# q and k parts copied straight into the stacks inside SBUF, in place of a round trip through DRAM

### Which function is being tuned?

```python
qkv = x @ qkv_w.T + qkv_b                      # x: (8, 512, 128)
q, k, v = heads(qkv)                           # 16 heads of 8
attn = einsum('bhnd,bhmd->bhnm', q, k) * SCALE + alibi
attn = where(rel > 0 or |rel| >= 32, -inf, attn)
x = layernorm(x + softmax(attn) @ v @ proj_w.T + proj_b)
gates, idx = top_k(sigmoid(x @ gate_w + gate_b), 2)
x = layernorm(x + shared_mlp(x) + sum(gates * expert_mlp(x)[idx]))
```

### What does the change do?

`q_dram` and `k_dram` go, with the step `store_parts` and its semaphore. `stack` now waits for the last part itself and issues 18 transfers from `parts` to the stacks, one for each block of 8 partitions of either stack. The order of the sync engine's other transfers stays. ScalarE's first part of the next batch now waits for the stack transfers, which read `parts`, in place of the DRAM stores.

```diff
-        PARTS_OUT = 16 * 3
-        STACK = 16 * 2 * PARTS
+        STACK = 16 * 2 * PARTS * PARTS
...
-            def store_parts(b):
-                if not is_first(b):
-                    sp.wait_ge(stack_in, STACK * b)
-                    apart(sp)
+            def stack(b):
+
                 sp.wait_ge(part2_done, b + 1)
-                apart(sp)
-                for dram, n in ((q_dram, PARTS), (k_dram[0:PARTS], PARTS), (k_dram[PARTS:], PARTS - 1)):
-                    sp.dma_start(dram.rearrange("n p t -> p n t"), parts[:, 0:n, 0 if dram is q_dram else 1, :])\
-                        .then_inc(parts_out, 16)
-
-            def stack(b):
-
-                sp.wait_ge(parts_out, PARTS_OUT * b + PARTS_OUT)
                 apart(sp)
                 if not is_first(b):
                     sp.wait_ge(sc_mm, 4 * b)
                     apart(sp)
-                one = PARTS * HD
-                q_rows, k_rows = (dram.rearrange("n (d h) t -> (n d) (h t)", h=H) for dram in (q_dram, k_dram))
                 for n in range(PARTS):
-
-                    for dst, src in ((q_stack, q_rows[0:one, :]), (k_stack, k_rows[n * HD:n * HD + one, :])):
-                        sp.dma_start(dst[n * one:(n + 1) * one, :, :].rearrange("p h t -> p (h t)"), src)\
+                    for m in range(PARTS):
+                        row = (n * PARTS + m) * HD
+                        sp.dma_start(q_stack[row:row + HD, :, :], parts[:, m, 0, :]).then_inc(stack_in, 16)
+                        sp.dma_start(k_stack[row:row + HD, :, :], parts[:, (n + m) % PARTS, 1, :])\
                             .then_inc(stack_in, 16)
...
             with sp.Fori(1, B - 3) as i:
                 spread_gates(i)
-                store_parts(i + 2)
                 load_xt(i + 3)
                 stack(i + 2)
                 store(i - 1)
                 load_x(i + 3)
...
                         if not first_pre:
-                            act.wait_ge(parts_out, PARTS_OUT * bp)
+                            act.wait_ge(stack_in, STACK * bp)
                         act.activation(parts[:, 0], qk[:, :, :], ACT.Copy).then_inc(part0_done, 1)
```

More of the change, by code:

```diff
@@ L96, in build @@
     gates_dram = nc.dram_tensor("gates_scratch", [E, N], F32, kind="Internal").ap()
-    q_dram = nc.dram_tensor("q_parts", [PARTS, HD * H, N], BF16, kind="Internal").ap()
-    k_dram = nc.dram_tensor("k_parts", [2 * PARTS - 1, HD * H, N], BF16, kind="Internal").ap()
     ctx = ExitStack()
@@ L198, in build @@
         part0_done, part1_done, part2_done = sem("part0_done"), sem("part1_done"), sem("part2_done")
-        parts_out = sem("parts_out")
         stack_in = sem("stack_in")
@@ L344, in stack @@
                     apart(sp)
-                one = PARTS * HD
-                q_rows, k_rows = (dram.rearrange("n (d h) t -> (n d) (h t)", h=H) for dram in (q_dram, k_dram))
                 for n in range(PARTS):
-                    for dst, src in ((q_stack, q_rows[0:one, :]), (k_stack, k_rows[n * HD:n * HD + one, :])):
-                        sp.dma_start(dst[n * one:(n + 1) * one, :, :].rearrange("p h t -> p (h t)"), src)\
+                    for m in range(PARTS):
+                        row = (n * PARTS + m) * HD
+                        sp.dma_start(q_stack[row:row + HD, :, :], parts[:, m, 0, :]).then_inc(stack_in, 16)
+                        sp.dma_start(k_stack[row:row + HD, :, :], parts[:, (n + m) % PARTS, 1, :])\
                             .then_inc(stack_in, 16)
-            store_parts(0)
             load_xt(1)
@@ L356, in _ @@
             load_x(1)
-            store_parts(1)
             load_xt(2)
@@ L361, in _ @@
             spread_gates(0)
-            store_parts(2)
             load_xt(3)
@@ L373, in _ @@
             spread_gates(B - 3)
-            store_parts(B - 1)
             stack(B - 1)
```

### What does the profiler show before the change?

How to read it: one execution, slowest core, us unless ns; L and a number is a source line. 1 busy time by engine, 2 the same in 40 slices (tenths; PEclk the granted TensorE clock), 3 DMA queues, 4 the chain that set the end, 5 groups by cost and what they waited for, 6 DMA issues and landing times.

```text
span 479.9 us, 13505 instructions
## 1 busy us (share of the span) xinstructions
PE 343.9 (72%) x5352; PEld 268.7 (56%) x5352; DVE 316.9 (66%) x700; ACT 179.0 (37%) x380; POOL 233.7 (49%) x187
## 2 busy tenths in 40 slices
PE   4113563998399777998499949985798767985883
PEld 1003452577267664777377737774576646773572
DVE  0203533985679684987589767978498759776672
ACT  3603224442436153444344353525262533331231
POOL 3303821465627661576436652757158623463082
PEclk9565585899789995999699978998699959997998
DMA  6681175077702982097606870398109720800350
GB/s 194 207 168 34 62 184 111 1 159 204 168 5 59 243 177 75 3 211 198 138 0 142 228 180 0 83 238 172 56 10 255 157 63 5 177 5 20 76 120 27
DMA packets 32029, 55.34 MB, mean 115 GB/s; under 512 B 2880, under 2 KB 20096, under 8 KB 30848
## 3 DMA queue, kind: packets, MB, share of 16 engines
q1 hardware_dynamic: 32000, 54.93, 47.5%
HBM read 44.17 MB, written 10.75 MB: 114 GB/s over the span
## 4 chain that ended last, share of the span: by engine, by line
DMA 39%; DVE 19%; PE 15%; issue 10%; POOL 9%; SPq 5%; ACT 3%; DVEq 0%; POOLq 0%; ACTq 0%
DMA k_stack<-k_parts 25%; DMA k_parts<-parts 14%; PE pd L740 5%; POOL parts L429 4%; SPq L350 3%; DVE ga L617 3%; DVE pt L649 2%; POOL sf L414 2%; DVE sf L639 2%; SPq L335 2%; PE sc L796 2%; POOL p_prev L421 1%; DVE mx L643 1%; DVE y L688 1%; PE m L708 1%
## 5 line engine op out<-in xcount | busy, mean ns | idle before, releaser
L434 POOL TENSOR_TENSOR hid<-hid,gate_rows 128x512 f32<-128x512 f32 x64 | 80.7, 1274 | 48.6 <-DMA gate_rows<-gates_scratch 34.9
L468 ACT ACTIVATE th<-pg 128x512 f32<-128x512 f32 (+1 forms) x72 | 42.9, 596 | 129.2 <-PE pg L710 129.2
L815 PE MATMUL bank<-vbd,p_own 128*32 128x36 f32 x1024 | 62.0, 206 | 26.6 <-POOL p_prev L421 18.1
L414 POOL TENSOR_TENSOR sf<-sf,mx 128x512 f32<-128x512 f32 x32 | 33.5, 1047 | 95.2 <-DVE mx L643 95.2
L815 PEld LDWEIGHTS bank<-vbd,p_own 128*32 128x32 f32 x1024 | 58.2, 116 | 35.5 <-issue 35.4
L421 POOL TENSOR_TENSOR p_prev<-pt,alibi_prev 128x512 f32<-128x512 f32 x32 | 56.2, 1756 | 41.4 <-DVE pt L649 41.4
L740 PEld LDWEIGHTS pd<-wd,hid 128*128 128x128 f32 x512 | 69.2, 207 | 8.9 <-issue 4.3
L740 PE MATMUL pd<-wd,hid 128*128 128x128 f32 x512 | 71.0, 291 | 1.2 <-POOL hid L434 1.2
L819 PE MATMUL bank<-vbd,p_prev 128*32 128x36 f32 x960 | 60.4, 203 | 0.0
L624 DVE SCALAR_TENSOR_TENSOR hid<-ga,pu 128x512 f32<-128x512 f32 (+1 forms) x72 | 49.1, 682 | 15.1 <-PE pu L710 14.1
L819 PEld LDWEIGHTS bank<-vbd,p_prev 128*32 128x32 f32 x960 | 57.1, 117 | 0.0
(11 more groups left out here) (97 smaller groups left out, 643.3 us busy)
## 6 DMA issues: line engine op xcount, KB each, us to landing
gate_rows<-gates_scratch SPq DMA_DIRECT2D x32, 512.0 KB, 8.1
q_stack<-q_parts SPq DMA_DIRECT2D x24, 384.0 KB
k_stack<-k_parts SPq DMA_DIRECT2D x24, 384.0 KB
q_parts<-parts SPq DMA_DIRECT2D x8, 384.0 KB, 8.7
k_parts<-parts SPq DMA_DIRECT2D x8, 384.0 KB, 9.1
xtin<-in_xt SPq DMA_DIRECT2D x8, 256.0 KB, 9.2
xtv<-in_xt SPq DMA_DIRECT2D x8, 256.0 KB, 9.0
xin<-in_x SPq DMA_DIRECT2D x8, 256.0 KB, 9.5
```

The source lines that it names most:

```text
L414: pool.tensor_tensor(flat, flat, mx[:, t % 2, :].rearrange("p (a w) -> p a w", w=1) .broadcast_to([128, G * SBT, W]), ALU.subtract).then_i ...
L434: pool.tensor_tensor(hid[:, j, :], hid[:, j, :], gate_rows[:, j - 1, :], ALU.mult).then_inc(gated, 1)
L468: act.activation(th[0:rows, j % 2, :], pg[0:rows, :], ACT.Tanh, scale=0.5).then_inc(tanh_out, 1)
L815: last = pe.matmul(dst, p_own[:, t % 2, g, s, :], vbd[:, b_, g].rearrange("p h d -> p (h d)"), start=True, stop=(b_ == 0), tile_position=( ...
```

### How fast was the old version?

| what | value |
|---|---|
| time, median of 3 runs | 481.76 us |
| the profiled execution's own span | 479.9 us |
| TensorE busy | 343.9 us (72%) |
| VectorE busy | 316.9 us (66%) |
| GpSimd busy | 233.7 us (49%) |
| ScalarE busy | 179.0 us (37%) |
| chain that ended last: DMA | 39% |
| of it `k_stack<-k_parts` | 25% |
| of it `k_parts<-parts` | 14% |
| `q_stack` and `k_stack`, bytes per batch | 6 x 384 KB = 2.36 MB |
| `gate_rows`, issue to landing, median | 8.1 us for 512 KB |

### What happened to the run time?

Run time went up by 35.3%.

The kernel after takes 653.89 us (median of 4 runs, 649.05 to 661.52), against 481.44 us for the kernel before measured beside it. The ratio is 1.353, with a 95% interval of 1.347 to 1.359. One of the four runs, the one of 661.52 us, counts as a slow execution, and the ratio is taken without it. The profiled execution spans 651.6 us, 171.7 us more than the 479.9 of before.

What follows compares the result with a forecast made beforehand. The prediction took the transfer from last part to first scores to bound each turn. Gates' 6 us plus 44 us against 27, or 45 against 22 without gates, gave +23 us a turn, 184 in all: 666 us, 8 in 10 between 540 and 715.

Steps and rivals of the forecast that it cites:

- The transfer between the last part of q and k and the first scores bounds each turn (27 of 51 us): Loop turn, GpSimd's last part at 259.2 us to stacks landed at 286.3: this transfer takes 27 us of every 51 us turn.
- What could be gained is about 3 us a turn: TensorE's idle time before the first scores: an instant transfer saves about 3 us a turn, about 10 in each filling turn.
- The prediction's 455 us for the stacks at 150 GB/s: Strongest way to a faster kernel: queues set the rate, stacks land in 16 us behind the gates; chance of faster 0.09.
- The rate follows the number of partitions written, 6.1 GB/s each, so 8 take 49 GB/s: Stack transfers: 147 GB/s over 24 partitions gives 6.1 each, so 8 take about 49 GB/s and 2.36 MB take 48 us.
- 44 us and not 48: Stack transfers: queues may drift apart and write several blocks at once, so 44 us is taken in place of 48.
- The gates, ahead in the queue, hold the copy for about 6 us: Turns with gates: their transfers hold the queue about 6 us before the stacks' 44 us; the first two turns have none.
- +23 us in each of eight batches: Part to scores: 6 plus 44 us against 27 in six turns, 45 against 22 in the first two; 184 us in all.
- The 18 issues of 0.4 us are hidden: Issuing a batch's 18 stack transfers, 0.4 us each, was claimed to be hidden.

### Why the time came out 172 us longer, as forecast

**The main cause.** Each of the 18 copies writes 8 neighbouring partitions, and such a copy moves only 54 to 56 GB/s, where the kernel before moved 147 GB/s into blocks of 24 partitions. The 2.36 MB of a batch's stacks therefore take 43 us in place of 16, and the batch's first scores wait for them. With the same copies, the same source and the same piece size, but the 8 rows 9 partitions apart, the rate was 183 to 191 GB/s and the kernel took 458.0 us. With the rows 2 apart it was 94 to 100 GB/s and 534.5 us. With the DRAM round trip kept and only the reads cut into blocks of 8 neighbours the stacks moved at 57 to 60 GB/s and the kernel took 670.8 us. What decides is thus where the rows lie, not that the copy starts in SBUF, nor its pieces of 1 KB, nor that there are 18.

The prediction said 666 us, with 540 to 715 as its range; 653.9 us were measured. Step by step:

- *The transfer between the last part of q and k and the first scores bounds each turn (27 of 51 us).* Right, though 27 was one turn's value and the mean of the loop's six turns was 28.0. Over the eight batches the first scores came later by 23.4, 22.0, 18.2, 20.7, 23.4, 21.9, 19.4 and 22.6 us more each time, which is 171.6 us, all of the 171.7 us by which the span grew.
- *What could be gained is about 3 us a turn, since TensorE idles 3.2 us before those scores, and about 10 us in each of the two filling turns at the start if the transfer cost nothing.* Right for the loop. With the rows 9 apart a turn takes 48.8 us (mean of the five from 119.98 to 364.11 us) in place of 51.5, and in six of the eight batches the scores do not wait for the stacks. The two filling turns each became 4.4 us shorter. The first batch's scores still waited 6.7 us for the stacks, so 10 us fits there; the second's no longer waited, so there the gain ended at 4.4 and 10 was too much. The prediction's 455 us for the stacks at 150 GB/s is close to the 458.0 of that kernel.
- *The rate follows the number of partitions written, 6.1 GB/s each, so 8 take 49 GB/s.* This step failed as a rule, and that its number came near is luck. The same 8 rows moved at 55, about 97 or about 185 GB/s by their spacing; at 9 apart it is 23 GB/s for a partition. The three rates that I had laid on one line (387, 223 and 147 GB/s for 128, 64 and 24 partitions) do not even lie on one: they are 3.0, 3.5 and 6.1 GB/s for a partition. What the rows share is the way into their neighbourhood. The Trainium skill, page "SBUF — State Buffer", section "Door 1: The DMA port swizzle", has four neighbouring partitions on one port of about 27 GB/s and 16 ports in all. By its formula for the port of a partition that makes two ports and an estimate of 54 GB/s for 8 neighbours, four ports and an estimate of 109 for 16, eight ports and an estimate of 218 for rows 9 apart. By the traces the first agrees (54 to 56) and the second nearly (94 to 100). The third was not reached: the rate was 183 to 191, and 180 to 188 also where nine transfers had been issued ahead, so the pace of the issues did not set it. What did is open.
- *44 us and not 48, since the queues may drift apart and write several blocks at once.* The size was right, 43 us, but no run shows the drift: the rate stayed at 54 to 56 GB/s from 28 to 44 us. So 44 is a rate by a rule that does not hold, 49 GB/s, raised to 54 for an effect that was not seen.
- *The gates, ahead in the queue, hold the copy for about 6 us.* The mechanism is right and the size was high: from part to scores the six turns with gates took 49.1 us in the mean (47.1 to 51.2), the two without 45.1, which leaves 4.0. An input load of 256 KB moves along with the gates, and the 4.0 us are not split between them.
- *+23 us in each of eight batches.* Slightly large in the loop, where the mean was 21.0 us: from part to scores it is 49.1 after and 28.0 before, in place of 50 and 27. The two filling batches had 23.4 and 22.0. That is the 12 us between 666 and 654.
- *The 18 issues of 0.4 us are hidden.* The size was off and nothing hung on it: mostly 0.6 to 0.7 us each at first, then one every 2.4 us at the pace of the data. With the rows 9 apart, 18 x 0.65 = 12 us is about as long as the copy itself, 13 us for 2.36 MB at 185 GB/s.

The Trainium skill, page "DMA: Bandwidth & Descriptors", section "Why a DMA increments its semaphore by 16 and not by 1", says that such a transfer runs on the largest number of engines up to 16 that divides the slowest dimension of both sides. For 8 rows here that is 8 of 16, and the traces come near it: the DMA share stood at 0.54 to 0.58 while the copies ran. It was not the limit, for at nearly the same share the rate went from 55 to 185 GB/s.

### What carries over to other kernels?

Before a transfer is reshaped, look at which partitions it writes, and not only at its bytes and hops: here 8 neighbouring rows moved at 55 GB/s, 8 rows 9 partitions apart at 185. Where the order of the rows is free, as in the contraction of a matmul whose two operands are permuted alike, they can be spaced out: here that cost nothing and turned a loss of 35% into a gain of 5%. If a DMA share of half comes with a low GB/s and the engine that issues seems busy for microseconds per transfer, suspect queues that wait for the place they write to, and move the rows to find out.

### What did the runs show of the hardware?

- A copy inside SBUF into 8 neighbouring partitions moved 54 to 56 GB/s, one into 8 of 16 neighbours 94 to 100, one into 8 rows 9 apart 183 to 191, all with the same source and at DMA shares of 0.54 to 0.58.
- A copy from DRAM into 8 neighbouring partitions moved at 57 to 60 GB/s, at a DMA share of 0.48 to 0.49.
- The busy share of the DMA engines counts the time in which they are held up at the destination: it was 0.58 at 55 GB/s and 0.54 at 185, with only the place of the rows changed.
- The issues of this 3-dimensional copy from SBUF took 0.60 to 0.79 us each, those of the reads of 8 rows from DRAM in 16 KB pieces 0.28 to 0.34 us. In the first copy into 8 neighbouring partitions from SBUF, ten transfers went out at that pace, and the sync engine was held at each further one, for 1.5 to 3.7 us; the 18 reads from DRAM, in fewer and larger pieces, never held it, though they drained no faster.
